# Transposing the first dispatched rows inside the last down products, and the second batch's projection behind the first values

**Trace summary.** One profiled execution on the slowest core, in us unless ns is written; L12 is line 12 of the kernel. 1 busy time (PEld: TensorE's weight loads), 2 busy tenths in 40 slices (PEclk: granted clock), 3 DMA queues, 4 the chain that ended last, 5 costly groups with the idle time before them and its releaser, 6 DMA issues.

```text
span 1984.4 us, 37034 instructions
## 1 busy us (share of the span) xinstructions
PE 1936.9 (98%) x12828; PEld 1531.8 (77%) x12828; DVE 1123.1 (57%) x2309; ACT 923.5 (47%) x2034; POOL 400.6 (20%) x503
## 2 busy tenths in 40 slices
PE   7999999999999999999999999999999999999999
PEld 4666666788879999888766666667888899998887
DVE  5877887533344446534578788865333444564345
ACT  6888887421123334311179888974211233342111
POOL 4333420240000001021333334203300000011121
PEclk9999999999999999999999999999999999999999
DMA  6112200331122345412330000013300233463123
GB/s 187 44 44 65 65 2 33 107 131 35 36 71 93 129 134 185 143 52 61 127 118 7 7 13 7 2 33 121 142 16 30 81 112 129 133 213 97 38 69 127
DMA packets 87499, 160.68 MB, mean 81 GB/s; under 512 B 6713, under 2 KB 38457, under 8 KB 87346
## 3 DMA queue, kind: packets, MB, share of 16 engines
q1 hardware_dynamic: 66434, 86.44, 13.6%
q0 software_dynamic: 20640, 71.71, 11.1%
q10 hardware_dynamic: 272, 0.52, 0.1%
HBM read 101.50 MB, written 57.15 MB: 80 GB/s over the span
## 4 chain that ended last, share of the span: by engine, by line
PE 87%; ACT 6%; issue 3%; DVE 3%; DMA 1%; DVEq 0%; SPq 0%; ACTq 0%; POOL 0%; POOLq 0%
PE bank L611 9%; PE bank L662 8%; PE bank L664 8%; PE bank L663 8%; PE bank L598 5%; PE bank L851 5%; PE bank L853 5%; PE bank L852 5%; PE bank L679 4%; PE bank L628 4%; PE bank L681 4%; PE bank L680 4%; ACT probs L951 3%; PE bank L870 2%; PE bank L872 2%
## 5 line engine op out<-in xcount | busy, mean ns | idle before, releaser
L951 ACT ACTIVATE probs<-lneg,nmax 128x512 f32<-128x512 f32 x512 | 364.8, 720 | 41.1 <-PE bank L611 32.5
L1165 DVE CUSTOM_DVE_ANT_0 lneg<-bank,bias 128x512 f32<-128x512 f32 x512 | 325.4, 685 | 47.6 <-PE bank L598 39.1
L611 PEld LDWEIGHTS bank<-ident,probs 128*128 128x128 f32 x2048 | 220.2, 141 | 102.0 <-ACT probs L951 58.6
L987 ACT ACTIVATE hid<-bank 128x512 f32<-128x512 f32 x88 | 52.4, 598 | 498.5 <-PE bank L664 485.2
L611 PE MATMUL bank<-ident,probs 128*128 128x128 f32 x2048 | 280.0, 280 | 1.5 <-DVE pT L1173 1.5
L662 PE MATMUL bank<-xt_hi,gu_hi 128*128 128x512 f32 x704 | 278.4, 395 | 0.0
L664 PE MATMUL bank<-xt_hi,gu_lo 128*128 128x512 f32 x704 | 278.1, 395 | 0.0
L663 PE MATMUL bank<-xt_lo,gu_hi 128*128 128x512 f32 x704 | 278.0, 395 | 0.0
L1213 DVE TENSOR_TENSOR hid<-bank,hid 128x512 f32<-128x512 f32 x88 | 60.9, 692 | 308.6 <-PE bank L664 299.3
L851 PE MATMUL bank<-gu_hi,xe_hi 128*128 128x352 f32 x584 | 195.0, 334 | 9.7 <-issue 5.9
L1173 DVE COPY pT<-bank 128x512 f32<-128x512 f32 x256 | 164.6, 685 | 51.1 <-PE bank L611 51.1
(11 more groups left out here) (170 smaller groups left out, 3266.9 us busy)
## 6 DMA issues: line engine op xcount, KB each, us to landing
raw_gu<-in_L_ffn_We_gate_up POOLq DMA_DIRECT2D x28, 704.0 KB, 5.7
xin<-rows SPq DMA_DIRECT2D x75, 256.0 KB, 2.7
rows<-ye SPq DMA_DIRECT2D x73, 256.0 KB, 2.0
rows<-filler SPq DMA_DIRECT2D x7, 1792.0 KB, 8.8
raw_dn<-in_L_ffn_We_down POOLq DMA_DIRECT2D x14, 512.0 KB, 4.4
out<-acc SPq DMA_DIRECT2D x7, 1024.0 KB, 4.5
acc<-in_x SPq DMA_DIRECT2D x6, 1024.0 KB, 7.9
raw_gu<-in_L_ffn_Ws_gate_up SPq DMA_DIRECT2D x8, 768.0 KB, 5.3
```

The lines of the kernel that those rows point to most:

```text
L611: last = nc.tensor.transpose(T_BANK[r % 2][:, k * P:(k + 1) * P], probs[:, r, k * P:(k + 1) * P], ident[:, :])
L951: nc.scalar.activation(probs[:, r, :], lneg[:, r, :], ACT.Exp, bias=nmax[:, n:n + 1], scale=-1.0, accum_out=rsum[:, n:n + 1]).then_inc(e_d ...
L1165: nc.vector.tensor_tensor_reduce(out=lneg[:, r, :], in0=S_BANK[r][:, :], in1=bias[:, s % TC, :], scale=-1.0, scalar=BIG, op0=ALU.add, op1= ...
```

**Starting point.**

- median of three runs: 1987.04 us (1987.03 to 1988.07)
- the profiled execution: 1986.27 us, span 1984.4 us
- granted TensorE clock, mean: 0.998
- TensorE busy with MATMUL: 1936.9 us (98%)
- VectorE / ScalarE / GpSimd busy: 1123.1 us (57%) / 923.5 us (47%) / 400.6 us (20%)

**Computes.**

```python
x = x + ffn(cond(x, mask, Wq, Wo), ...)

# cond
q = xt @ Wq.T                                  # heads of width 32
scores = scale * einsum('bhqd,bhkd->bhqk', qh, qh)
logits = (scores * cmask + (1 - cmask) * NEG) * rmask
out = (softmax(logits) @ qh) @ Wo.T

# ffn
sh = silu_and_mul(x @ Ws_gate_up) @ Ws_down    # shared, times sigmoid(x @ W_sgate.T)
rw, sel = top_k(softmax(x @ W_router.T), 2)
h = silu_and_mul(einsum('th,ehi->eti', x, We_gate_up))
sparse_out = einsum('eth,te->th', einsum('eti,eih->eth', h, We_down), combine)
```

**Modification.** On TensorE the transposes of the first dispatched rows stand before the last down tile of the first shared pair, with the read of the first tile's number; those of the second rows stand between the first gate and the first up product. Expert 0's tile count and expert 1's first tile are read before the hidden rows are transposed, and handed to the expert loop. VectorE's subtraction for the first rows stands before its last accumulation of the pair. In attention, the first projection of the second batch is issued right behind the values of the first batch.

```diff
--- before.py
+++ after.py
@@ -665,12 +665,14 @@
                                                     stop=(k == KT - 1))
                         last.then_inc(done, 1)
 
-            def down(which, before, n, l, blk):
+            def down(which, before, n, l, blk, between=None):
                 pieces = [i for i, piece in enumerate(PIECES[which]) if piece[0] == l]
                 if l % NG == 0:
                     pe.wait_ge(dn_lo_ok, 1 + blk + l // NG + 1)
                 pe.wait_ge(hlo_ok, 1 + before + pieces[-1] + 1)
                 for tt in range(TPG):
+                    if tt == TPG - 1 and between is not None:
+                        between()
                     y = l * TPG + tt
                     pe.wait_ge(acc_ok, 1 + YT * n + max(y - 1, 0))
                     o = Y_BANK[y % 2][:, :]
@@ -707,17 +709,12 @@
                         probs_transposed(m, s - 1, 1)
 
                     if at == 1 and ahead_:
-                        if next_bi == 1:
-                            pe.wait_ge(x_in[0], 16 * (half + 1))
-                            pe.wait_ge(v_ok, 1 + 2 * next_b)
                         if next_bi == 2:
                             for g in range(1, NG):
                                 pe.wait_ge(x_in[g], 16 * (half + 1))
                         pe.wait_ge(rr_ok, 1 + UPB * (before_b + 1))
                         if next_bi >= 2:
                             project_split(half, next_bi, 0)
-                        else:
-                            project(next_bi, 0)
                     if at == 2 and ahead_:
                         pe.wait_ge(qT_done, 1 + DC * next_b + 1)
                         if next_bi >= 2:
@@ -772,6 +769,9 @@
                 step_of(0, 0, False, True)
                 for n in range(2):
                     values(half * BH, n, (M_BANK, C_BANK)[n])
+                pe.wait_ge(x_in[0], 16 * (half + 1))
+                pe.wait_ge(v_ok, 1 + 2 * half * BH + 1)
+                project(1, 0)
                 if half > 0:
                     pe.wait_ge(acc_ok, 1 + YT * SPAIRS * half)
                 for s in range(1, GPB):
@@ -816,7 +816,7 @@
                 nc.tensor.matmul(R_BANK[1][:, NT * E:NT * E + E], ones[:, :], ahead[:, NT, :],
                                  start=True, stop=True).then_inc(place_mm, 1)
 
-                def pair(which, blk):
+                def pair(which, blk, between=None):
                     n, before = half * SPAIRS + which, CHT * half + which * len(PIECES[0])
                     for l in range(UNITS):
                         if l % NG == 0:
@@ -830,10 +830,7 @@
                             down(which, before, n, l - 1, blk)
                     if which == 1 and half < HALVES - 1:
                         project(0, 1, C_BANK)
-                    down(which, before, n, UNITS - 1, blk)
-
-                pair(0, half * NBLK)
-
+                    down(which, before, n, UNITS - 1, blk, between)
 
                 def rows_transposed(x):
                     pe.wait_ge(x_ld, 16 * (x + 1))
@@ -842,7 +839,7 @@
                         last = nc.tensor.transpose(ET_BANK[:, k * P:(k + 1) * P], xin[:, k * P:(k + 1) * P], ident[:, :])
                     last.then_inc(tx_done, 1)
 
-                def gate_up_rows(s, j):
+                def gate_up_rows(s, j, between=None):
                     pe.wait_ge(xl_ok, 1 + s + half + 1)
                     for o_bank, off, done, free in ((EG_BANK, 0, eg_done, es_done), (EU_BANK, I, eu_done, em_done)):
                         pe.wait_ge(free, 1 + s)
@@ -852,6 +849,8 @@
                             nc.tensor.matmul(o, xe_hi[:, k, :], gu_lo[j][:, k, w], start=False, stop=False)
                             last = nc.tensor.matmul(o, xe_lo[:, k, :], gu_hi[j][:, k, w], start=False, stop=(k == KT - 1))
                         last.then_inc(done, 1)
+                        if between is not None and o_bank is EG_BANK:
+                            between()
 
                 def hidden_transposed(s):
                     pe.wait_ge(em_done, 1 + s + 1)
@@ -879,20 +878,27 @@
                     hidden_transposed(s)
 
                 blk0 = half * NBLK + 2
-                begin = first_tile(pe, 0)
-                rows_transposed(begin + half)
+                read = []
+
+                def first_rows():
+                    read.append(first_tile(pe, 0))
+                    rows_transposed(read[0] + half)
+
+                pair(0, half * NBLK, first_rows)
+                begin = read[0]
                 pe.wait_ge(gu_lo_ok, 1 + blk0 + 1)
-                gate_up_rows(begin, 0)
-                rows_transposed(begin + half + 1)
+                gate_up_rows(begin, 0, lambda: rows_transposed(begin + half + 1))
+                count0, after0 = tile_count(pe, 0), first_tile(pe, 1)
                 hidden_transposed(begin)
                 pe.wait_ge(acc_ok, 1 + YT * (SPAIRS * half + 1))
                 pe.sem_inc(passed[0], 1)
 
-                def experts(i, later):
+                def experts(i, later, begin, n, after):
                     for j in range(2):
                         e = 2 * i + j
-                        begin, n = first_tile(pe, e), tile_count(pe, e)
-                        after = first_tile(pe, e + 1)
+                        if e > 0:
+                            begin, n = first_tile(pe, e), tile_count(pe, e)
+                            after = first_tile(pe, e + 1)
                         pe.wait_ge(dn_lo_ok, 1 + blk0 + e + 1)
                         pe.sem_inc(passed[0], 1)
                         with pe.Fori(1, n) as q:
@@ -904,8 +910,8 @@
                             down_before(tile(after, 0), j)
 
                 for i in range(EPAIRS - 1):
-                    experts(i, True)
-                experts(EPAIRS - 1, False)
+                    experts(i, True, begin, count0, after0)
+                experts(EPAIRS - 1, False, begin, count0, after0)
                 pair(1, half * NBLK + E + 2)
 
 
@@ -1219,8 +1225,10 @@
                 nc.vector.tensor_tensor(h_lo[:, l % 2, c, :], hid[:, i % 2, :], h_hi[:, l % 2, c, :].bitcast(F32),
                                         ALU.subtract).then_inc(hlo_ok, 1)
 
-            def accumulate(n, l, finished=None):
+            def accumulate(n, l, finished=None, between=None):
                 for tt in range(TPG):
+                    if tt == TPG - 1 and between is not None:
+                        between()
                     y = l * TPG + tt
                     t = (l % NG) * TPG + tt
                     dve.wait_ge(y_done, 1 + YT * n + y + 1)
@@ -1375,10 +1383,7 @@
                             combine(n, t)
                     if which == 1 and half < HALVES - 1:
                         q_scaled((half + 1) * BH, 0)
-                    accumulate(n, UNITS - 1, finished)
-
-                pair(0, half * NBLK)
-
+                    accumulate(n, UNITS - 1, finished, between)
 
                 def rows_low(x):
                     dve.wait_ge(xh_ok, x + 1)
@@ -1410,7 +1415,7 @@
 
                 blk0 = half * NBLK + 2
                 begin = first_tile(dve, 0)
-                rows_low(begin + half)
+                pair(0, half * NBLK, lambda: rows_low(begin + half))
                 split_dn_low(blk0, 0)
                 hidden_rows(begin)
                 rows_low(begin + half + 1)
```

**Predicted.** TensorE was taken to bound the kernel, with MATMUL busy in 98% of the span. Dispatch 5.3 plus projection 2.7 made 8.0 us, less 0.5 for imperfect overlap, giving 1979.5 us, range 1976.5 to 1983.5.

**Effect.** Change in run time: -0.57%.

| | before | after |
|---|---|---|
| median | 1987.04 us (five runs, 1986.80 to 1988.07) | 1976.19 us (five runs, 1975.66 to 1976.40) |
| ratio | | 0.9943, 95% interval 0.9929 to 0.9958 |
| span of the profiled execution | 1984.4 us | 1973.8 us |

The five runs of after and the five of before do not overlap.

A forecast was written before the change was run, and what follows sets the result against it.

The forecast's parts named there:

- The clock at the dispatch: First half's row dispatch: waits of 1.49 and 1.94 us were counted, with no term for slower matmuls behind them.
- The dispatch waits: Row dispatch to the experts, once per half: first gate product 1.7 us earlier, 2.9 us per half together, 5.3 counted.
- The cut for a read that "may stay exposed": Register reads at the dispatch: 5.3 us counted instead of 5.8, as part of the read might not be hidden.
- The attention: Second batch's projection moved into waits of 2.85 and 3.44 us for row maxima: 0.7 us first half, 2.0 second.
- The allowance of 0.5 us for pieces that don't overlap: Whole kernel: 0.5 us taken off the summed 8.0 us for pieces that don't overlap fully.
- The way to the other side: Second row load late between gate and up, reads exposing about 2 us per half, ScalarE returning attention's gain; slower 0.02.

**Why the prediction was right in kind and too small.**

The main cause of the gain is that TensorE's waits at two places of each half, the dispatch of rows to the experts (1.5 and 1.9 us) and the start of attention (2.9 and 3.4 us), were covered by its own work. TensorE is busy in 98% of the span, so time saved there reached the end. With the dispatch part of the change alone the kernel took 1980.19 us, with the projection part alone 1983.47, against 1987.37 for the kernel before in the same set of runs: 7.2 and 3.9 us, whose sum of 11.1 agrees with the whole 10.85 within the spread. Of the 10.6 us between the traces of before and after, 6.7 are waits covered (5.80 at the dispatches, about 0.44 in each attention), 3.1 the granted clock that no longer falls (1.56 and 1.53, differences between the two halves), and 1.2 a shift at the end of the experts, less 0.34 for a later start. The split at the second half's attention is good to about 0.2 us only.

The measured 1976.19 us lies 0.3 us below the range of 1976.5 to 1983.5. The gain that it added up, 7.5 us, was 3.1 us short of the 10.6 between the traces. Step by step:

- **The clock at the dispatch.** This is the step that failed: the forecast priced the first half's waits of 1.49 and 1.94 us as waits alone, and put the slower matmuls behind them at nothing. Behind the second wait, gate products of 352 columns take 0.49 us instead of 0.32 from 584.07 to 587.54 us, at a granted clock of 0.51. In the first half the stretch from the shared block to the first expert down product gave 4.41 us, and in the second, which had kept its clock, 2.95. The 1.56 us between them (4.41 less the 2.85 of the waits) is the term that was left out. Filling the same waits with matmuls that compute nothing kept the clock at 1.00, and won 1.5 us back in the first half against the second. The forecast did see the lowered clock at the attention, and sized that one well.
- **The dispatch waits.** The forecast took the first gate product to start 1.7 us earlier and the next one 2.9 us earlier, and counted 5.3 us for the two halves where its own terms gave 5.8. The trace has 1.63 us for the first product (from an offset of -0.10 to -1.73), 2.85 for the next (to -2.95) and 2.95 for the second half's stretch: 5.80 in all. The cut for a read that "may stay exposed" found nothing: with the reads before the transposes the remaining wait of 0.32 us is VectorE's. Reading the registers in the old place, all else as in after, made the span 5.3 us longer, 3.4 of it by the wait itself. One reading was off without touching the sum: the second wait begins 5.4 us behind the start of the gate product (580.59 less 575.23), not 5.9.
- **The attention.** 0.7 and 2.0 us were counted, 0.44 and 1.97 measured. ScalarE takes over as argued: in the first half TensorE's next waits are 0.34 us for ScalarE's copy of the transposed probabilities and 0.31 for the row maximum. The 0.44 leans on a later start; from the second to the sixth group of scores, where the start plays no part, the gain is 0.53 us, and 0.01 with the projection left in its place. In the second half most of the 1.97 is the clock: with 3.6 us of idle matmuls put into the wait, and nothing moved, the same stretch was 1.7 us shorter, so that covering the wait itself was worth 0.2 to 0.5 us there. That the 2.0 came out is therefore right in its cause as well.
- **The allowance of 0.5 us for pieces that don't overlap** found nothing to be spent on. The start came 0.34 us later instead; TensorE's first wait, for a load, ends at 6.66 us in before and at 6.79 to 7.09 in the five other traces, ahead of anything that was changed.
- **Not foreseen:** 0.60 and 0.57 us at the end of the experts. In the first half about 0.5 us of it coincides with weights whose copy started 8.9 us after the issue instead of 9.4. The same gain was 0.45 and 0.25 us with the dispatch part alone, and with the projection part alone -0.02 in the first half, which ran in step with before up to there, and 0.52 in the second. That it is a shift of the transfer's timing is argued from these rows and was not isolated.
- **The way to the other side** (second row load late, reads exposed, attention gain returned) did not occur. The second transposes run at 575.43 us with no wait, between gate and up.

Together, from the forecast 7.5 us: +0.5 and +0.5 for cuts not needed, +1.56 for the clock at the first dispatch, +1.17 at the end of the experts, -0.29 in attention, -0.34 at the start give 10.6 us. With the clock term alone the forecast would have been 1977.9 us, inside its range; it took the two cuts and the unforeseen 1.17 as well to leave it.

The Trainium skill, in "TensorE: Matmul & The Clock Gate", Part 1, says that a clock gate sets the array's rate by how busy the array has been recently. By that rule a wait can cost its length and then some of the work behind it; the traces agree, with two stretches of 0.83 over 10 us in before and none at these places in after, but the second half's dispatch of before had the same waits and kept its clock.

**What to carry to other kernels.**

Where TensorE bounds the kernel, price a wait by its length and by the durations of the matmuls that follow it: if the same shape takes 0.49 us behind the wait and 0.32 elsewhere, closing the wait returns that too. Compare two places of the same code in one trace before trusting either, since one can have the drop and the other not. Put register reads ahead of a dependency that TensorE will wait on anyway, while matmuls are still queued, and start a chain of transpose, copy and subtraction one tile ahead of the work that it feeds.

**What the runs showed of the hardware.**

- The clock drop behind a wait isn't the same from one execution to the next. With the same code and waits of 1.6 and 2.0 us at the second half's dispatch it held in before and fell in the kernel with the projection part alone. Each drop at a dispatch cost about 1.5 us.
- The spread between runs goes with the clock. Every run has a mean granted clock on record, and in each kernel that shows more than one value the runs with a lower clock are the slower ones; only in before do the times of neighbouring values overlap (medians 1986.43 us at 0.998, 1987.37 at 0.997 and 1988.24 at 0.996). The two kernels without long waits stand at 0.999 to 1.000. The waits are those of the traced execution, 1.4 us or more, behind the first load:

| kernel | long waits on TensorE | mean granted clock | times, us |
|---|---|---|---|
| before | 6, of 1.5 to 3.4 us | 0.996 to 0.998 | 1986.0 to 1989.6 |
| dispatch part alone | 2, of 2.4 and 3.5 us | 0.997 to 0.999 | 1977.9 to 1981.8 |
| projection part alone | 4, of 1.5 to 2.0 us | 0.998 to 0.999 | 1983.1 to 1985.9 |
| after, registers read in the old place | 2, of 2.0 us | 0.997 to 0.999 | 1980.5 to 1983.4 |
| before, waits filled with idle matmuls | none | 0.999 to 1.000 | 1987.0 to 1988.6 |
| after | none | 1.000 | 1975.7 to 1976.4 |

- Work in TensorE's waits is nearly free: about 20 us of matmuls added to the kernel before (9.9 us in each half) changed its time by a ratio of 1.0001 (0.9991 to 1.0011). The six waits add up to 13 us, and of what overran them a part was paid back by the clock: eight of the ten runs stand at 1.000, none of before above 0.998.
- Three register reads behind a dependency show as about 2 us of "issue" idle time on TensorE; elsewhere in the expert loops, where matmuls are queued ahead of such reads, the waits put down to "issue" that the trace shows are 0.15 to 0.31 us.
